# Between two graph layers: node tiles in batches of four with staggered steps, and one 256-column matmul for two products

### What is the reference?

```python
h = relu(layernorm(x))
x = x + concat([h, agg]) @ weights_matrix      # agg: segment_max of relu(h[trg] @ fc_w + fc_b), 512 wide
h = relu(layernorm(x))                         # layer 1 starts from this h
msg  = relu(concat([h[src], edge_attr]) @ W_msg + b_msg)
mean = segment_sum(msg, dst) / maximum(counts, 1)
u = concat([h, mean]) @ W_upd + b_upd          # then layernorm(u) * gamma + beta
x = x + relu(layernorm(u) * gamma + beta + h)
```

### Which lines change?

Batches have four tiles, the last one two. The steps of a batch (moments, roots and scale, h, turning, products, bias) are each put behind one of the next six tiles, on each engine. Each tile is measured one tile after its sum. The upper halves of W_msg and W_upd lie side by side in one [128, 256] array, so one matmul makes both products of a tile, and one VectorE instruction adds both biases of a batch. Turned h has two PSUM banks of its own. The own part in DRAM is laid out by partition, with all tiles of a partition in one row.

```diff
+def batches_of(s, width, last_ones):
+    whole = s.tiles - sum(last_ones)
+    assert whole % width == 0
+    sizes = [width] * (whole // width) + list(last_ones)
+    firsts = [sum(sizes[:b]) for b in range(len(sizes))]
+    return list(zip(firsts, sizes))
+
+def make_lagging(batches):
+    ends = {first + size - 1: (b, first, size) for b, (first, size) in enumerate(batches)}
+    return lambda tile, lag: [ends[tile - lag]] if tile - lag in ends else []
...
-    batches = s.tiles // BATCH
+    W = 4
+    batches = batches_of(s, W, (2,))
+    lagging = make_lagging(batches)
+    until = s.tiles + 7
...
-        turned = ctx.enter_context(nc.psum_tensor("between_turned", [P, 8, P], F32))
-        product = ctx.enter_context(nc.psum_tensor("between_product", [P, 8, D], F32))
-        own_product = turned
+        turned = [ctx.enter_context(nc.psum_tensor(f"between_turned{k}", [P, W, P], F32)) for k in range(2)]
+        product = ctx.enter_context(nc.psum_tensor("between_product", [P, W, 2, D], F32))
...
         @block.vector
...
-            for b in range(batches):
-                if b:
-                    make_scale_and_shift(norm, dve, b - 1)
-                for t in range(BATCH):
...
-                dve.wait_ge(y_added, (b + 1) * BATCH)
-                measure_rows(norm, dve, b, lambda t: x_of(b * BATCH + t))
-                if b:
-                    use_h(b - 1)
-            make_scale_and_shift(norm, dve, batches - 1)
-            use_h(batches - 1)
+            of_tile = {first + t: (b, t) for b, (first, size) in enumerate(batches) for t in range(size)}
+            for tile in range(until):
+                if tile + 2 < s.tiles:
+                    merge(tile + 2)
+                for b, first, size in lagging(tile, 2):
+                    dve.wait_ge(rooted, b + 1)
+                    dve.reciprocal(inverse[:, b % 2, 0:size], root[:, b % 2, 0:size]).then_inc(inverted, 1)
...
+                if tile < s.tiles:
+                    update(tile)
+                    if tile:
+                        b, t = of_tile[tile - 1]
+                        measure(b, tile - 1, t)
...
+                for b, first, size in lagging(tile, 1):
+                    dve.wait_ge(measured, first + size)
+                    for t in range(size):
+                        dve.bn_aggr(moments[:, b % 2, t, :], statistics[:, b % 2, t, :]).then_inc(moments_made, 1)
+                for b, first, size in lagging(tile, 4):
+                    dve.wait_ge(h_ready, first + size)
+                    dve.tensor_tensor(mem.h_beta[:, first * D:(first + size) * D].rearrange("p (t d) -> p t d", d=D),
+                                      h[:, b % 2, 0:size], mem.beta[:].unsqueeze(1).to_broadcast([P, size, D]),
+                                      ALU.add).then_inc(h_beta_made, 1)
+                for b, first, size in lagging(tile, 6):
+                    k = b % 2
+                    dve.wait_ge(product_ready, b + 1)
...
+                    dve.tensor_tensor(parts[:, k, 0:size], product[:, 0:size],
+                                      mem.b_both[:].unsqueeze(1).to_broadcast([P, size, 2, D]), ALU.add
+                                      ).then_inc(parts_ready, 1)

         @block.scalar
...
+            for tile in range(until):
+                for b, first, size in lagging(tile, 2):
+                    act.wait_ge(moments_made, first + size)
+                    act.activation(root[:, b % 2, 0:size], moments[:, b % 2, 0:size, 1], ACT.Sqrt,
+                                   bias=mem.eps[:, 0:1]).then_inc(rooted, 1)
+                if tile < s.tiles:
                     act.wait_ge(best_turned, tile + 1)
...
+                for b, first, size in lagging(tile, 2):
+                    act.wait_ge(shifted, b + 1)
...
+                    normalise(b, first, range(size)[0:2])
+                for b, first, size in lagging(tile, 3):
+                    normalise(b, first, range(size)[2:])
+                for b, first, size in lagging(tile, 4):
+                    act.wait_ge(h_turned, b + 1)
+                    reach(act, product_ready, b - 1)
+                    act.copy(hT[:, b % 2, 0:size], turned[b % 2][:, 0:size]).then_inc(hT_ready, 1)

         @block.tensor
...
+            for tile in range(until):
+                if tile + 1 < s.tiles:
+                    turn_best(tile + 1)
+                if tile < s.tiles:
                     project(tile)
+                for b, first, size in lagging(tile, 5):
+                    pe.wait_ge(hT_ready, b + 1)
+                    reach(pe, parts_ready, b)
+                    for t in range(size):
+                        mm = pe.matmul(product[:, t].rearrange("p two d -> p (two d)"), hT[:, b % 2, t, :],
+                                       mem.w_both[:], start=True, stop=True)
+                    mm.then_inc(product_ready, 1)
+                for b, first, size in lagging(tile, 4):
+                    pe.wait_ge(h_ready, first + size)
+                    reach(pe, hT_ready, b - 1)
+                    for t in range(size):
+                        turn = pe.transpose(turned[b % 2][:, t, :], h[:, b % 2, t, :], mem.ident)
+                    turn.then_inc(h_turned, 1)

         @block.sync
...
+                sp.dma_start(mem.message_dram[first * P:(first + size) * P, :].rearrange("(t p) d -> p t d", p=P),
+                             parts[:, k, 0:size, 0, :]).then_inc(message_stored[k], 16)
+                sp.dma_start(mem.own_dram[:, first * D:(first + size) * D].rearrange("p (t d) -> p t d", d=D),
+                             parts[:, k, 0:size, 1, :]).then_inc(own_stored[k], 16)
...
-        mem.own_dram = nc.dram_tensor("own_dram", (s.tiles // BATCH * P, BATCH * P), F32).ap()
+        mem.own_dram = nc.dram_tensor("own_dram", (P, s.tiles * d), F32).ap()
```

More of the change, by code:

```diff
@@ L1267, in gather_last_rows @@
                                 bass.IndirectOffsetOnAxis(staged[:, k, t:t + 1], 0)).then_inc(landed[k], 16)
+def batches_of(s, width, last_ones):
[7 more added lines that the diff above has]
+    return lambda tile, lag: [ends[tile - lag]] if tile - lag in ends else []
 def nodes_between_layers(nc, s, mem):
     D, C, H = s.d, s.chunks, s.hid
-    batches = s.tiles // BATCH
+    W = 4
+    batches = batches_of(s, W, (2,))
+    lagging = make_lagging(batches)
+    until = s.tiles + 7
     with phase(nc) as (ctx, semaphore):
-        norm = make_norm(nc, ctx, semaphore, mem, "norm_b")
         def sem(name):
@@ L1282, in sb @@
             return ctx.enter_context(nc.sbuf_tensor("between_" + name, shape, dt))
[L1284 to L1287, removed]
+        merged, h_ready, h_turned, hT_ready, h_beta_made, product_ready, parts_ready = (
+            sem(x) for x in ("merged", "h_ready", "h_turned", "hT_ready", "h_beta_made", "product_ready",
+                             "parts_ready"))
         best_turned, agg_ready, y_ready, y_added = (
             sem(x) for x in ("best_turned", "agg_ready", "y_ready", "y_added"))
+        measured, moments_made, rooted, inverted, shifted = (
+            sem(x) for x in ("measured", "moments_made", "rooted", "inverted", "shifted"))
         landed = [sem(f"landed{t}") for t in range(BATCH)]
@@ L1293, in nodes_between_layers, with x_of @@
         agg = sb("agg", [P, 2, C, P])
-        h, message = sb("h", [P, 2, BATCH, D]), sb("message", [P, 2, BATCH, D])
-        hT, own = sb("hT", [P, 2, BATCH * P]), sb("own", [P, 2, BATCH, D])
+        h, hT, parts = sb("h", [P, 2, W, D]), sb("hT", [P, 2, W, P]), sb("parts", [P, 2, W, 2, D])
+        statistics, moments = sb("statistics", [P, 2, W, 6]), sb("moments", [P, 2, W, 2])
+        root, inverse, shift = (sb(x, [P, 2, W]) for x in ("root", "inverse", "shift"))
         best_bank = [ctx.enter_context(nc.psum_tensor(f"between_best{q}", [P, C, P], F32)) for q in range(2)]
         y_bank = [ctx.enter_context(nc.psum_tensor(f"between_y{q}", [P, 512], F32)) for q in range(2)]
-        turned = ctx.enter_context(nc.psum_tensor("between_turned", [P, 8, P], F32))
-        product = ctx.enter_context(nc.psum_tensor("between_product", [P, 8, D], F32))
-        own_product = turned
+        turned = [ctx.enter_context(nc.psum_tensor(f"between_turned{k}", [P, W, P], F32)) for k in range(2)]
+        product = ctx.enter_context(nc.psum_tensor("between_product", [P, W, 2, D], F32))
         block = ctx.enter_context(nc.Block())
-        def x_of(tile):
-            return mem.x[:, tile * D:(tile + 1) * D]
+        def x_of(tile, tiles=1):
+            return mem.x[:, tile * D:(tile + tiles) * D]
         @block.gpsimd
@@ L1321, in merge, with update @@
                 dve.tensor_tensor(rows[:, t, 0, :], rows[:, t, 0, :], rows[:, t, 1, :], ALU.max).then_inc(merged, 1)
[L1323 to L1338, removed]
+            def update(tile):
+                dve.wait_ge(y_ready, tile + 1)
+                dve.tensor_tensor(x_of(tile), y_bank[tile % 2][:, 0:D], x_of(tile), ALU.add).then_inc(y_added, 1)
```

(82 more changed lines are left out.)

### What did one profiled run look like?

The page is one execution under the profiler, slowest core; times in us unless marked ns, Lnnn a source line. Parts: engine busy times, 40 slices in busy tenths (PEclk is TensorE's granted clock), DMA queues, the critical chain, the costliest instruction groups (busy, mean ns, idle before and its releaser), DMA issues. The chain is left out here.

```text
span 4742.5 us, 60133 instructions
## 1 busy us (share of the span) xinstructions
PE 3453.8 (73%) x14456; PEld 2102.7 (44%) x14456; DVE 2696.2 (57%) x6052; ACT 1229.1 (26%) x3247; POOL 3312.5 (70%) x3452
## 2 busy tenths in 40 slices
PE   3467888888889999989676666666666666666644
PEld 3433343444444444444576444444444444444433
DVE  9878888888666666666465333333333333333336
ACT  6501111111112222222365222222222222222223
POOL 0057777777777777777575777777777777777765
PEclk8779999999999999999798888888888888888865
DMA  4046677667777777777686555555555555555533
GB/s 117 29 168 246 247 252 257 251 246 262 258 263 264 262 263 265 264 263 262 194 249 186 154 157 159 157 157 160 157 158 158 155 157 159 159 158 157 158 106 117
DMA packets 345524, 925.80 MB, mean 195 GB/s; under 512 B 81998, under 2 KB 123126, under 8 KB 295320
## 3 DMA queue, kind: packets, MB, share of 16 engines
q1 hardware_dynamic: 167272, 556.12, 31.8%
q0 software_dynamic: 119296, 264.20, 21.2%
q10 hardware_dynamic: 58800, 103.64, 6.5%
HBM read 383.83 MB, written 539.80 MB: 195 GB/s over the span
## 5 line engine op out<-in xcount | busy, mean ns | idle before, releaser
L839 POOL DMA_INDIRECT e_rows<-h_dram,index x1564 | 1523.1, 974 | 739.1 <-issue 476.4
L750 POOL DMA_INDIRECT e_rows<-message_dram,e_staged x1564 | 1476.6, 944 | 516.0 <-issue 445.6
L888 DVE SCALAR_TENSOR_TENSOR e_best<-e_best,mask,e_z 128x512 f32<-128x512 f32 x1564 | 1168.5, 747 | 522.4 <-PE e_z L924 422.6
L924 PE MATMUL e_z<-fc_w,e_hT 128*128 128x512 f32 x3128 | 1450.1, 605 | 1.3 <-DVE e_best L888 1.1
L1114 PE MATMUL e_z<-e_rows,ident_wide 128*128 128x512 f32 x782 | 535.0, 773 | 520.1 <-DMA e_rows<-message_dram,e_staged 519.0
L924 PEld LDWEIGHTS e_z<-fc_w,e_hT 128*128 128x128 f32 x3128 | 574.2, 195 | 568.8 <-issue 482.7
L1174 DVE SCALAR_TENSOR_TENSOR e_total<-e_total,mask,e_message 128x128 f32<-128x128 f32 x1564 | 542.7, 347 | 277.5 <-ACT e_message L1144 98.9
L945 ACT COPY e_hT<-e_turned 128x512 f32<-128x512 f32 x391 | 229.1, 586 | 1670.6 <-PE e_turned L916 1633.7
L743 DVE COPY e_staged<-index 128x4 int32 (+1 forms) x392 | 76.5, 196 | 974.7 <-PE e_z L1117 971.6
L1117 PEld LDWEIGHTS e_z<-wm_attr,e_attrT 128*128 128x128 f32 x3128 | 499.4, 227 | 252.3 <-issue 252.3
L1144 ACT ACTIVATE e_message<-e_z 128x512 f32<-128x512 f32 x391 | 227.6, 582 | 1070.5 <-PE e_z L1117 1064.3
(11 more groups left out here) (174 smaller groups left out, 2513.3 us busy)
## 6 DMA issues: line engine op xcount, KB each, us to landing
best_dram<-e_best SPq DMA_DIRECT2D x391, 1024.0 KB
result_dram<-e_total ACTq DMA_DIRECT2D x391, 256.0 KB
e_attr<-in_edge_attr_dram SPq DMA_DIRECT2D x391, 224.0 KB
e_rows<-h_dram,index POOLq DMA_INDIRECT x1564
e_rows<-message_dram,e_staged POOLq DMA_INDIRECT x1564
e_attr<-in_edge_attr_dram SPq DMA_DIRECT2D x391, 30.0 KB
h_dram<-h SPq DMA_DIRECT2D x14, 448.0 KB
message_dram<-between_message SPq DMA_DIRECT2D x14, 448.0 KB, 4.7
```

The costliest lines, as they stand in the source:

```text
L750: pool.indirect_dma_start(rows[:, ch, j, :], None, table, bass.IndirectOffsetOnAxis(staged[:, ch, j:j + 1], 0)).then_inc(landed[ch], 16)
L839: pool.indirect_dma_start(rows[:, ch, j, :], None, mem.h_dram, bass.IndirectOffsetOnAxis(mem.index[edges.n][:, c + j:c + j + 1], 0)).then_ ...
L888: dve.scalar_tensor_tensor(best[:, ch, j, :], state, mem.mask[edges.n][:, c + j:c + j + 1], z[j][:], ALU.add, ALU.max).then_inc(scanned, 1)
L924: pe.matmul(z[j][:], hT[:, k, j, :], mem.fc_w[:], start=True, stop=True).then_inc(z_ready[j], 1)
```

### How fast was the old version?

| | before |
|---|---|
| time, median of 3 (lowest to highest) | 4748.82 us (4747.99 to 4749.82) |
| the profiled execution: its time, its span | 4744.42 us, 4742.5 us |
| busy PE, DVE, ACT, POOL, share of the span | 73%, 57%, 26%, 70% |
| stage between the layers: first gather to last store's issue | 2298.0 to 2594.8 us |
| granted TensorE clock, mean of the span | 0.891 |

### Faster or slower?

Run time stayed within half a per cent, down by 0.3%.

| | before | after |
|---|---|---|
| time, median of 10 (lowest to highest) | 4749.75 us (4747.99 to 4754.52) | 4736.00 us (4732.45 to 4739.84) |
| ratio, 95% interval | | 0.997 (0.996 to 0.998) |
| the profiled execution: its time, its span | 4744.42 us, 4742.5 us | 4739.84 us, 4737.9 us |
| first gather to last gather (starts) | 260.7 us | 262.5 us |
| tail: start of the last gather to the end of the last own store's issue | 36.1 us | 26.5 us |

The kernel is 13.75 us faster, 0.3%. The gathers take as long as before; the tail is 9.6 us shorter.

The account below looks back on a forecast made before the run. GpSimd's issue of the 196 gathers was taken to bound the stage. A tail 18.7 us shorter and 3 us less contention sum to 21.7 us less: 4727 us, between 4714 and 4738.

Parts of the forecast that it names:

- What bounds the stage: Gathers of end rows: GpSimd issuing all 196, 1.337 us apart, sets the pace; evening out other work gains nothing meanwhile.
- the tail term: After the last gather starts: only a batch of two remains, so 36.1 us becomes 17.4, 18.7 us less.
- The second term: Contention of gathers with VectorE's work on rows in SBUF: an even pace shifts merges, 3 us less of at most 11.
- The way to slower: Gathers: every merge lands fully on one, costing 0.47 us, 46 us in place of 16.7; about 4759 us; slower 0.03.

### Why the forecast had the direction and a sum that was too large

The forecast was 21.7 us less, 4727 us, between 4714 and 4738; measured were 13.75 us less, 4736.0 us, ratio 0.997 (0.996 to 0.998). That the time lies in the range is in part luck: the stage itself became 8.7 us shorter in the traces, 10.3 and 10.8 in two kernels nearly the same, which alone would have ended at 4738 to 4741 us, at the upper end of the range or above it.

**What bounds the stage.** The forecast said that GpSimd's issue of the 196 gathers bounds the stage, and that evening out the other engines' work is worth nothing while they go on. That held. First to last gather took 260.7 us before and 262.5 after, and between gathers GpSimd was idle for its own issue alone. With the merge (VectorE's maximum of two gathered rows) cut to 16 of 512 columns, and all bytes still gathered, it took 251.5 us.

**The main cause.** The change is faster because it shortens what is left to do when the last gather has started: 36.1 us before, 26.5 after. A short last batch alone does not do it. A kernel with the old blocks of steps, but with batches of seven, then five, then two, had a tail of 33.7 us and a time that its interval does not tell from before (0.9984 to 1.0003): its last stretch was as short as in the change (12.7 us against 12.8), but a block of seven stood ahead of it. Spreading the steps over batches of four takes that block away; which of the two, the spreading or the smaller batch, matters more was not run. The gain does not need the wide matmul: with two 128-column products in its place the tail was 27.2 us and the kernel 12.4 us faster than before.

**The step that failed: the size of the tail term.** The forecast set 5 us until the last rows are there, 4.4 us from their merge to the last residual (the sum into x) "as now", and 8 us for the rest, 17.4 us, since the engines "keep up with the gathers, and only a batch of two remains". Measured were 5.2, 8.45 and 12.83 us, 26.5 in all.

- The 4.4 us were taken from a stretch in which seven tiles follow one another with nothing in between. In the changed kernel, ScalarE works in order, and per batch it stands 2.0 us at the copy of turned h and 2.2 us at the roots, while the next tile is ready for its bias and relu. With these two steps put behind the tile, merge to residual fell from 8.45 to 6.0 us and the tail to 23.3 us; the kernel was 21.6 us faster than before (ratio 0.995, 0.9933 to 0.9966), as the gathers also came closer together. What is still left over the 4.4 us falls where, in the trace of that kernel, eight products (1.89 us at full clock) stand ahead of the last tile's projection on TensorE.
- The 8 us assumed that two tiles remain. Six do: the batch of four ahead of them has its h made only after the last tile's bias and relu, and its eight products stand ahead of the last batch on TensorE. TensorE had been idle for some 3 us, the granted clock was at 0.50, and they took 3.78 us. With that idle time filled by needless transposes they took 1.99 us, and the last piece 10.1 us in place of 12.83. Most of the idle time itself comes from ScalarE's order: the turned h of the four was there at 2577.8 us, and its copy began at 2580.45, behind the roots and the h of the last batch. No kernel with that copy ahead of them was run.

**The second term.** The forecast counted 3 us, of at most 11, for an even pace that would part the merges from the gathers, since "in the first tiles, which had that pace," a gather came each 1.28 us. This was misread. These rows of the trace before (start us, us, engine) show the first gathers, the first merge, and VectorE's first step of a batch:

```profile
2298.00 0.99 POOL L1312 DMA_INDIRECT between_rows<-best_dram,last  x1 [9.25 <-POOLq L84]
...
2302.89 0.69 DVE L1321 TENSOR_TENSOR between_rows<-between_rows 128x512 f32<-128x512 f32 x1 [6.26 <-DMA between_rows<-best_dram,last]
2303.05 1.35 POOL L1312 DMA_INDIRECT between_rows<-best_dram,last  x1 [0.30 <-issue]
...
2324.77 1.46 POOL L1312 DMA_INDIRECT between_rows<-best_dram,last  x1 [0.30 <-issue]
...
2325.76 1.45 DVE L1233 BATCH_NORM_STATS2 norm_b_statistics<-x 128x6 f32<-128x128 f32 x7
```

The first four gathers, which meet no merge, came each 1.26 us; the first twenty, with merges but no step of a batch, each 1.34 us, no closer than the 1.337 of the whole stage. So the trace before already spoke against the term, and it did not come: the long gathers cost 16.7 us before, 18.4 after, and 16.2 and 18.5 in two kernels with the same order on VectorE (one with two 128-column products, one with TensorE's idle time filled). The contention is there (the narrow merge took 11.0 us off the gathers), but the spread order does not part the two; where the merges fall depends on when VectorE comes to them, and ScalarE's other order alone brought the cost to 12.0 us. The Trainium skill, SBUF — State Buffer, section "Who interferes with whom", says that a VectorE instruction with two SBUF inputs contends with a GpSimd instruction that reads SBUF, and that one with at most one such input, outside VectorE's two-port modes, does not. The traces agree: gathers, which take their row numbers from SBUF, took 0.95 us beside the sums that read PSUM, and those that met a merge or a sum for `h_beta` (h plus beta, both in SBUF) 1.10 us in the mean.

**The way to slower** was that every merge would cost its gather 0.47 us, 46 us in all. The 18.4 us measured are well under it.

**What is not accounted for.** The two profiled executions are 4.6 us apart, the medians 13.75: the one before was faster than all ten runs of its kernel (4744.42 us), the one after the slowest of its ten. Between them the stage is 8.7 us shorter and the last stage 2.7, but what runs ahead of the stage is 3.0 us longer and the edges of layer 1 are 3.8; neither was changed, and their gathers were slower in the one after (median 947 ns against 944). In the kernels with two 128-column products and with TensorE's idle time filled, whose stage is nearly that of the change, it was 10.3 and 10.8 us shorter and the time 12.4 and 13.0, so some 2 us seem to lie outside the stage. The last stage took 164.2 to 166.6 us in the six kernels with the own part laid out by partition, 166.9 in the one without; the layout was not tried alone, and this stays open.

### What carries over to other kernels?

Where one queue paces a stage and never waits, ask first what the other engines still have to do when its last item starts; that tail is what a reordering can shorten. The pace can move as well, where the engines contend: ScalarE's other order took 6.7 us off the 262.5 us of gathers, as the merges met them otherwise. Price the tail by walking the order of each engine from that point, counting every batch that is unfinished there, and not by the same steps in a stretch where nothing stands between them. An engine that works in order should do the ready step of the next tile before it waits for a batch's step.

### What did the runs show of the hardware that was not expected?

Only two of VectorE's instructions lengthened a gather's issue on GpSimd, the merge and the sum for `h_beta`, which both read two operands from SBUF: up to 1.45 us in place of 0.95 in the changed kernel. Sums with one operand in PSUM and the statistics left it at 0.94 to 0.95 us, even a sum of 1.21 us that covered nearly the whole gather. It takes length too: with the merge cut to 16 columns (0.17 us in place of 0.68), which still reads two operands from SBUF, the 55 gathers that met one and no sum for `h_beta` took 0.95 us in the mean.
